# Attention remade: a second, transposed set of scores with the row maximum as extra contraction rows, and operands stacked through DRAM

### What is the reference?

```python
mod = silu(cond) @ ada_w.T + ada_b          # shift, scale, gate; per sequence
h = modulate(layernorm(x), shift, scale)
q, k, v = split_heads(h @ qkv_w.T + qkv_b)
attn = softmax(where(mask, q @ k.T * HD ** -0.5, -1e9))   # causal in block 1
x = x + gate * ((attn @ v) @ proj_w.T + proj_b)
h = modulate(layernorm(x), shift2, scale2)
x = x + gate2 * (gelu(h @ fc1_w.T + fc1_b) @ fc2_w.T + fc2_b)
```

### What does the change do?

Only attention is changed (and the constants that it needs).

- A unit of work is now a "duo": four sequences and four head pairs, 1024 columns in two PSUM banks. A group has 4 duos in place of 8 units.
- Queries and keys hold both heads of a pair at partitions 0 and 64 with their three split parts in 48 rows each (49 with the mask row). The split parts are written to a DRAM tensor and read back in that order, through a ring of four buffers. Before, they went from SBUF to SBUF by DMA, with the other head's rows of the query set to zero.
- Scores are made per head, 64x64, with 48 or 49 contraction rows, 128 matmuls per group in place of 64. They are used for the row maximum alone.
- The maximum is split in two float16 rows times -1/32768, transposed by one matmul, copied by ACT and moved by DMA into two further rows of the query operand; the key operand has 32768 in these rows. A second set of 128 matmuls per group makes the scores less the maximum, transposed. The exponential reads them from PSUM and writes the transposed probabilities. The subtraction, the probabilities' transposes and their copy are gone.
- In block 0 the query's validity is multiplied into the projected queries (`q_mask`) and the mask rows, in place of a scale per sequence in the exponential.
- The values' low part is computed by DVE straight from PSUM, in place of ACT copy, DVE cast and POOL subtraction.
- The fills share two PSUM banks in place of three; both sets of scores and the heads' outputs take two each, with one buffer of each.

Longer removed stretches are left out here; they stand in the listing above.

```diff
 HP = PAIRS // 2
-UG = 2 * TG
+DUOS = TG
+RING = 4
 SLOT = 2 * HD
-MASK_ROW = 3 * SLOT
+MASK_ROW = 3 * HD
+GUARD = 32768.0
...
         self.ht = sb("modulated", [P, 2, 2, KD, GT], F16)
         self.tmp = sb("normed_or_scaled", [P, TG * D], F32)
...
+        self.qb_dram = nc.dram_tensor("query_mask_rows", [SEQS, SEQ], F16, kind="Internal").ap()
+        self.qk_dram = nc.dram_tensor("split_rows", [GROUPS, KD, PAIRS, HD + 1, 4, GT], F16, kind="Internal").ap()
+        self.valid_dram = nc.dram_tensor("valid_rows", [SEQS, SEQ], F16, kind="Internal").ap()
...
-        S_BANK, T_BANK, O_BANK, W_BANK = (0, 1), 2, (4, 7), (3, 5, 6)
+        p32 = m.wm_l[:, :].bitcast(F32).rearrange("p (b n) -> p b n", b=2)
+        pt = m.wm_h[:, :].rearrange("p (b h n) -> p b h n", b=2, h=2)
+        valid = m.pt[:, 0, :, :].rearrange("p b n -> p (b n)").rearrange("p (b n) -> p b n", b=2)
+        MR = 2 * HP * GS
+        mrow = m.pt[0:MR, 1, 0, 0:2 * P].rearrange("p (c n) -> p c n", c=2)
...
+        S_BANK, T_BANK, O_BANK, W_BANK = (0, 1), (2, 3), (4, 5), (6, 7)
         ROWS = MASK_ROW + 1 if masked else MASK_ROW
-        s_centred = sem("centred")
+        ROWS_T = ROWS + 2
...
-        FILL = ((("V0", 0),), (("K1", 1),), (("O1", -1), ("V1", 0)), (("Y0", -1), ("X0", 2), ("X1", 2)),
-                (("Y1", -1),), (("B0", -1), ("B1", -1)), (("Q0", 2), ("O0", 0)), (("Q1", 2), ("K0", 2)))
+        N_STK = 12 * 16
...
+        FILL_A = ((("V0", 0),), (("V1", 0),), (("Y0", -1), ("Y1", -1)), (("B0", -1), ("B1", -1)))
+        FILL_B = ((("O0", -1), ("M1", 0), ("X0", 2), ("X1", 2)), (("O1", -1),),
+                  (("M0", 1), ("K0", 2), ("Q0", 2)), (("K1", 2), ("Q1", 2)))
...
         OFFSET = dict(use for slot in FILL for use in slot)
-        LEAD = [(name, 0) for name in ("X0", "X1", "Q0", "Q1", "K0", "K1")] + \
-               [(name, 1) for name in ("X0", "X1", "Q0", "Q1", "K0")]
-        TAIL = [(name, GROUPS - 1) for name in ("O1", "Y0", "Y1", "B0", "B1")]
...
+            def stack(g, c, r, free):
+                done = 2 * g + c + 1
+                block_of = m.qk_dram[bass.ds(g, 1), c].squeeze(0)
+                def write(t, sem):
+                    sp.dma_start(block_of[:, 0:HD, t:t + 2, :].rearrange("a r t n -> a r (t n)"),
+                                 src[:, c, t:t + 2, :].rearrange("p t n -> p (t n)")).then_inc(sem, 16)
+                def read(st, slot, t, rows=HD):
+                    for par in range(2):
+                        r0 = par * SEQ + slot * HD
+                        sp.dma_start(st[r0:r0 + rows].rearrange("r (a n) -> r a n", a=HP),
+                                     block_of[par * HP:(par + 1) * HP, 0:rows, t, :].rearrange("a r n -> r a n")) \
+                            .then_inc(s_stk[c], 16)
+                last = HD + 1 if masked else HD
+                sp.wait_ge(s_kh, done)
+                sp.wait_ge(s_qh, done)
+                write(Q_HI, s_wh[c])
+                sp.wait_ge(s_kl, done)
+                sp.wait_ge(s_ql, done)
+                write(Q_LO, s_wl[c])
+                free()
+                sp.wait_ge(s_wh[c], 16 * (g + 1))
+                read(q_st[r], 0, Q_HI)
+                read(q_st[r], 1, Q_HI)
+                read(k_st[r], 1, K_HI)
+                read(k_st[r], 2, K_HI, last)
+                sp.wait_ge(s_wl[c], 16 * (g + 1))
...
+                read(q_st[r], 2, Q_LO, last)
+            load_valid(0, 0)
+            load_valid(1, 1)
+            sp.wait_ge(s_guard, 2 * RING)
+            stack(0, 0, 0, lambda: None)
...
-                    stack(s.g + 2, s.parity, UG * s.g + UG)
+                    load_valid(s.g + 2, s.parity)
+                    stack(s.g + 2, 0, here, lambda: sp.wait_ge(s_scores, DUOS * s.g + 5))
+                    stack(s.g + 2, 1, here + 1, lambda: sp.wait_ge(s_scores, DUOS * s.g + 7))
...
             def q_hi(n, w, c):
...
+                if positive(16 * n):
+                    act.wait_ge(s_wh[c], 16 * n)
+                ps = full(w)
+                if masked:
+                    act.wait_ge(s_qm, 2 * n + c + 1)
+                act.activation(src[:, c, Q_HI, :], ps, ACT.Copy).then_inc(s_qh, 1)
+            def k_hi(n, w, c):
+                if positive(16 * n):
+                    act.wait_ge(s_wh[c], 16 * n)
+                act.activation(src[:, c, K_HI, :], full(w), ACT.Identity,
+                               bias=m.vcol("qkv_b", 2 + c) if masked else 0.0).then_inc(s_kh, 1)
+            def max_rows(n, w, c, r):
+                if positive(N_MD * n):
+                    act.wait_ge(s_mdma[c], N_MD * n)
+                act.activation(mrow[:, c, :], full(w)[0:MR, 0:P], ACT.Copy).then_inc(s_mr, 1)
+                act.wait_ge(s_mr, 2 * n + c + 1)
                 for par in range(2):
-                    last = act.activation(v[:, :, par, :], ps, ACT.Copy, scale=m.parmask[:, par:par + 1])
-                last.then_inc(s_qh, 1)
...
+            def v_hi(n, w, h):
+                if positive(DUOS * n - 1 + h):
+                    act.wait_ge(s_out, DUOS * n - 1 + h)
                 ps = full(w).rearrange("p (t a c) -> p t a c", t=2, a=PAIRS)
-                v = v32[:, h].rearrange("p t (a s) c -> p t a s c", s=2)
                 for ab in range(2):
-                    r = slice(ab * SEQ, (ab + 1) * SEQ)
-                    last = act.activation(v[r, :, :, ab, :], ps[r], ACT.Copy)
-                last.then_inc(s_v32, 1)
...
+                    last = act.activation(value_block(h, 0, ab), ps[ab * SEQ:(ab + 1) * SEQ], ACT.Copy)
+                last.then_inc(s_vh, 1)
+            def exp(g, d):
+                n = DUOS * g + d
+                act.wait_ge(s_st, n + 1)
                 if positive(n - 1):
...
+                    act.wait_ge(s_pl, n - 1)
+                out = p32[:, d % 2, :].rearrange("p (u a q) -> p a u q", a=2, q=SEQ)
+                ps = m.psum[:, T_BANK[0]:T_BANK[1] + 1, :].rearrange("p a (u q) -> p a u q", q=SEQ)
+                act.activation(out, ps, ACT.Exp, scale=SM_SCALE).then_inc(s_exp, 1)
+            def probs_hi(g, d):
+                n = DUOS * g + d
+                act.wait_ge(s_exp, n + 1)
+                if positive(n - 1):
+                    act.wait_ge(s_out, n - 1)
+                act.activation(pt[:, d % 2, 0, :], p32[:, d % 2, :], ACT.Copy).then_inc(s_ph, 1)
...
+            def scores(g, d, parity):
+                c, tt = divmod(d, 2)
+                at_hand(N_STK * (g + 1), DUOS * g + d)
+                pe.wait_ge(s_guard, 2 * RING)
+                if tt == 0:
+                    pe.wait_ge(s_stk[c], N_STK * (g + 1))
+                if positive(DUOS * g + d):
+                    pe.wait_ge(s_max, DUOS * g + d)
+                q, k = q_st[2 * parity + c], k_st[2 * parity + c]
+                for i in range(2):
+                    b = m.psum[:, S_BANK[i], :]
+                    if not masked:
+                        pe.matmul(b.rearrange("p (a k) -> p a k", k=SEQ), m.identb[:, :],
+                                  m.causal[:, :].unsqueeze(1).to_broadcast([P, 2 * HP, SEQ]), start=True, stop=False,
+                                  skip_group_check=True)
+                    for p in range(HP):
+                        for ab in range(2):
+                            seq = 4 * tt + 2 * i + ab
+                            c0 = (2 * p + ab) * SEQ
+                            cols = slice(p * GT + seq * SEQ, p * GT + (seq + 1) * SEQ)
+                            for par in range(2):
+                                rows = slice(par * SEQ, par * SEQ + ROWS)
+                                last = pe.matmul(b[par * SEQ:(par + 1) * SEQ, c0:c0 + SEQ], q[rows, cols], k[rows, cols],
+                                                 start=masked, stop=True, skip_group_check=not masked)
+                last.then_inc(s_scores, 1)
+            def scores_t(g, d, parity):
+                c, tt = divmod(d, 2)
+                at_hand(N_MD * (g + 1), DUOS * g + d)
+                pe.wait_ge(s_guard, 2 * RING)
+                if tt == 0:
+                    pe.wait_ge(s_mdma[c], N_MD * (g + 1))
+                if positive(DUOS * g + d):
+                    pe.wait_ge(s_exp, DUOS * g + d)
+                q, k = q_st[2 * parity + c], k_st[2 * parity + c]
                 if not masked:
...
-                                         start=(i == 0), stop=(i == 2))
+                    for par in range(2):
+                        b = m.psum[:, T_BANK[par], :]
+                        pe.matmul(b.rearrange("p (a q) -> p a q", q=SEQ), m.identb[:, :],
+                                  m.causal_t[:, :].unsqueeze(1).to_broadcast([P, 2 * HP, SEQ]), start=True, stop=False,
+                                  skip_group_check=True)
+                for i in range(2):
+                    for p in range(HP):
+                        for ab in range(2):
+                            seq = 4 * tt + 2 * i + ab
```

(158 more changed lines are left out.)

515 lines of the change are left out of this document (206 added, 309 removed).

### What does the profiler show before the change?

How to read it: one execution, slowest core, us unless ns; L and a number is a source line. 1 busy time by engine, 2 the same in 40 slices (tenths; PEclk the granted TensorE clock), 3 DMA queues, 4 the chain that set the end, 5 groups by cost and what they waited for, 6 DMA issues and landing times. The chain is left out here.

```text
span 1830.2 us, 38718 instructions
## 1 busy us (share of the span) xinstructions
PE 1539.6 (84%) x12760; PEld 962.3 (53%) x12760; DVE 1489.8 (81%) x3384; ACT 945.8 (52%) x1707; POOL 823.5 (45%) x688
## 2 busy tenths in 40 slices
PE   4277877877776999999976888888888599999998
PEld 3156665655664444445433566666666344444454
DVE  7668888989896888888865899999999677777775
ACT  2167878787784333333214777777777322333332
POOL 5157676777762411111112787777876311111110
PEclk9689999999998999999997999999999799999999
DMA  8233333242431000000004243243343000000001
GB/s 280 50 74 86 77 80 86 70 94 61 104 76 44 4 1 0 0 0 0 0 1 98 63 101 86 69 102 71 85 93 86 24 12 24 23 23 23 23 23 35
DMA packets 89259, 103.00 MB, mean 56 GB/s; under 512 B 17698, under 2 KB 63588, under 8 KB 89188
## 3 DMA queue, kind: packets, MB, share of 16 engines
q1 hardware_dynamic: 89188, 102.09, 22.3%
HBM read 18.13 MB, written 8.40 MB: 14 GB/s over the span
## 5 line engine op out<-in xcount | busy, mean ns | idle before, releaser
L1437 ACT ACTIVATE stacked_qk<-psum,vectors 128x512 f32<-128x512 f32 x256 | 176.1, 688 | 339.0 <-PE psum L1473 337.0
L1473 PE MATMUL psum<-modulated,mlp_w_hi 128*128 128x512 f16 x1024 | 264.5, 381 | 8.3 <-DVE mlp_w_lo L531 8.3
L1486 PE MATMUL psum<-stacked_qk,mlp_w_hi 128*128 128x512 f16 x1024 | 268.0, 379 | 0.0
L1380 POOL TENSOR_TENSOR normed_or_scaled<-normed_or_scaled,modulation 128x512 f32<-128x512 f32 x64 | 65.8, 1049 | 351.0 <-DVE normed_or_scaled L1551 351.0
L798 POOL TENSOR_TENSOR probs_t<-mlp_w_hi,probs_t 128x512 f16<-128x512 f32 x128 | 148.1, 1157 | 160.1 <-ACT probs_t L889 160.1
L798 POOL TENSOR_TENSOR mlp_w_hi<-mlp_w_hi 128x512 f16<-128x512 f32 x128 | 148.3, 1159 | 95.5 <-ACT mlp_w_hi L889 95.3
L1159 DVE TENSOR_REDUCE row_max<-psum 128x8 f32<-128x512 f32 x256 | 174.9, 683 | 15.7 <-PE psum L999 14.5
L1583 DVE TENSOR_TENSOR stacked_qk<-stacked_qk 128x512 f16<-128x512 f32 x256 | 177.3, 693 | 8.8
L1167 DVE TENSOR_TENSOR scores<-psum,row_max 128x512 f32<-128x512 f32 x256 | 176.4, 689 | 1.0
L1010 PE MATMUL psum<-identity_f,scores 128*128 128x128 f32 x1024 | 158.6, 278 | 20.9 <-ACT scores L873 14.4
L882 ACT ACTIVATE mlp_w_hi<-psum 128x512 f32<-128x512 f32 x256 | 153.1, 598 | 43.4 <-PE psum L1010 40.5
(11 more groups left out here) (157 smaller groups left out, 3322.6 us busy)
## 6 DMA issues: line engine op xcount, KB each, us to landing
stacked_qk<-split_qk SPq DMA_DIRECT2D x384, 128.0 KB, 2.3
stacked_qk<-split_qk SPq DMA_DIRECT2D x384, 64.0 KB, 2.0
x_tokens<-in_x SPq DMA_DIRECT2D x4, 2048.0 KB, 9.3
out_x<-x_tokens SPq DMA_DIRECT2D x16, 512.0 KB, 2.9
split_qk<-in_L_cond_ada_w SPq DMA_DIRECT2D x1, 1536.0 KB, 12.5
stacked_qk<-in_L_cond_Wada SPq DMA_DIRECT2D x2, 768.0 KB, 10.2
split_qk<-in_L_cond_fc_w SPq DMA_DIRECT2D x1, 1024.0 KB, 5.5
stacked_qk<-in_L_cond_fc_w SPq DMA_DIRECT2D x1, 1024.0 KB, 4.8
```

The source lines that it names most:

```text
L1437: act.activation(act32[:, b % NG, :], m.psum[:, b % H_BANKS, :], func, bias=m.vcol(bias1, b), scale=1.0 / MLP_SCALE).then_inc(s_act, 1)
L1473: last = pe.matmul(m.psum[:, b % H_BANKS, :], w_1(w, k, b), m.ht[:, s.parity, h, k, :], start=(i == 0), stop=(i == len(terms) - 1))
L1486: last = pe.matmul(m.psum[:, Y_BANK[fo], :], w_2(w, j, fo), hid[:, h, j, :], start=(j == 0 and i == 0), stop=(j == JM - 1 and i == 2))
```

### What were the times without the change?

| what | value |
|---|---|
| median of three runs | 1828.5 us (1827.85 to 1832.78) |
| the profiled execution, its span | 1830.2 us |
| PE busy | 1539.6 us (84%), 12760 matmuls |
| DVE busy | 1489.8 us (81%), 3384 instructions |
| ACT busy | 945.8 us (52%), 1707 instructions |
| POOL busy | 823.5 us (45%), 688 instructions |
| DMA | 103.00 MB in 89259 packets |
| stretch 90 to 500 us (attention of block 0) | DVE 352.01, PE 323.42, ACT 313.88, POOL 294.43 us of 410 |
| stretch 1000 to 1400 us (attention of block 1) | DVE 368.65, PE 338.65, POOL 302.29, ACT 294.22 us of 400 |

### What was expected?

Attention was taken as bound by VectorE before and TensorE after; near 2.8 us gained on each of 32 groups, 90 us, against perhaps 5 us more at the start, gave 1742 us, range 1665 to 1830.

### Did it help?

New time over old: 1.2474, so slower.

| kernel | median, us | runs |
|---|---|---|
| before | 1828.5 | 1827.85 to 1832.78 |
| after | 2282.9 | 2279.97 to 2287.35 |

The ratio is 1.2474, with a 95% interval of 1.2452 to 1.2496: 454 us slower. The forecast was 1742 us.

What follows compares the result with a forecast made beforehand.

Steps and rivals of the forecast that it cites:

- VectorE was the bound and would fall to about 22 us per group: Attention: VectorE's 28.6 us per group of 8 units become about 22, by dropped subtractions, half the query splits and paired units.
- small steps: Small VectorE work on the maxima, part of the 2.5 to 3 us per group that VectorE was to gain.
- 256 small matmuls would cost 7.4 us per group: TensorE, attention: 256 small matmuls added per group at 29 ns each, less if the array's two halves overlap.
- the rival given for the slow side: Small matmuls overlap nothing and pay for array shape changes, two fill banks serialise: 29.5 us per group, 1860 us; slower: 0.16.
- TensorE would be the bound with short waits, a period of 25.5 to 26 us: Attention: TensorE's pitches sum to 22 to 24 us per group; with waits 25.5 to 26, gaining near 2.8 us.
- The round trip through DRAM has over a slot of slack: Attention operands: their write to DRAM and read back should stay off the path, with over a slot to spare.
- Two fill banks in place of three: Attention: two banks for 16 fills, named among TensorE's waits and, as serialising projection, masking and splits, in the slow case.
- The start: Start of the kernel: more small DMAs cost perhaps 5 us.

### Why was the prediction wrong?

The main cause of the 454 us is that TensorE, which works in a fixed order, now stands in loops that run through other engines and transfers, and that its clock falls when it stands. A group takes 13.9 us more in block 0 and 11.5 us more in block 1 (43.1 for 29.2, 39.4 for 27.9). TensorE's waits grew by 10.4 and 4.8 us of that; the rest is TensorE's own time, by the estimate below most of it the lower clock. Two loops account for 269 us: with the maximum's way left out (not split, transposed, moved or subtracted) and the operands read from rows written long before (so that 14 of 16 groups score group 0's queries and keys), the kernel took 2014 us in place of 2283. The largest wait is at the transposition of the split row maxima, 215.4 us in 64 waits. Keeping the maxima, but splitting them at once and putting their transposition in the score bank that they were read from, where no fill waits, together with the old rows, took the time to 2059 us.

- **VectorE was the bound and would fall to about 22 us per group: the level right, the fall not.** It was busy 217.78 us of 400 in block 0 and 194.60 of 350 in block 1, that is 23.5 and 21.9 us of a group of 43.1 and 39.4. Before, it was busy 266.64 and 280.51 of 300 us, 26.0 and 26.1 us per group. So it fell by 2.5 and 4.2 us and not by 6 to 6.5: the forecast started from the whole period, 28.6 us, as if VectorE were never idle (busy is the time in which it had an instruction; the durations of its instructions, which overlap a little, add up to more). And the 128x32 scaling of the maxima, counted among small steps, took 1.13 us in the mean, 2.3 us per group. An engine that was the bound and becomes free gives its time back only if the next one can run at its own pace.
- **256 small matmuls would cost 7.4 us per group: too dear, and not what failed.** At the full clock, 32 of the first kind took 0.63 us and 32 of the transposed kind 0.31 us in block 0, so 256 take 4 x (0.63 + 0.31) = 3.8 us; in block 1 it was 0.74 and 0.38 us, 4.5 in all. The fear that small matmuls overlap nothing, the rival given for the slow side, is refuted by these pitches; its other half, the serial fill banks, was real. That rival's time, 1860 us, was too low as well.
- **TensorE would be the bound with short waits, a period of 25.5 to 26 us: this is the step that failed.** The waits were named, the one for the maxima behind VectorE's normalisation among them, and sized at 2 to 4 us together. In block 0 the waits listed for TensorE add up to 209 us between 130 and 680 us, 38% of the time, so 16.3 of 43.1 us per group; in block 1 to 134 us between 1270 and 1850 us, 23%, so 9.1 of 39.4 us. Before, they were 5.9 and 4.3 us. A wait of this kind is the length of everything that the other engine has in its queue ahead of the awaited result. For the maxima it was: values' low part, waiting in turn for ScalarE; a scaling held by GpSimd; reciprocal; normalisation. Their order could be read from the diff.
- **The clock was not in the sum at all.** It was taken as full, as it was before (0.96 and 0.99 in the attention blocks). After the change it was 0.77 and 0.83. Around one wait it was 1.00, then 0.68, then 0.50. TensorE's time without listed waits (the period less the waits) rose from 23.3 to 26.8 us per group in block 0 and from 23.6 to 30.3 in block 1. At the full clock its work changed much less. In block 0 scores and transposes took 5.4 us per group before and take 3.8 now. In block 1, with the causal mask, they took 8 x 0.88 us per group (1202.10 to 1202.98 us in the timeline before) and take 4 x 2.29 us (1517.62 to 1519.91 us in the one after), 2.1 us more, since the mask's wide matmuls are doubled. The two small transpositions of the maxima are 0.5 us. What is left is 4 to 5 us per group in both blocks, some 140 us of the whole. That is an estimate of what the clock costs, by subtraction; no run changed the clock alone.
- **"The round trip through DRAM has over a slot of slack": false in block 0.** With all transfers kept, but reads that wait for no write of their group, block 0 fell from 43.1 to 37.5 us per group and block 1 stayed. The prediction gave no sum for the slack. The queue has a write, a landing of 4.2 us, 12 reads over 10 us, a second write and 12 more reads, and then the validity row on which the next masking depends: 43.9 us from one group's write to the next, with no slack in them. In block 1, without masking and with quicker reads (12 in 5.7 to 7.0 us), the queue has time left.
- **Two fill banks in place of three** were named as a danger and given no term of their own. The kernel before with this alone took 1913 us, 84 us or 4.5% more. How much of the change's time it makes up isn't shown, since no bank is free in it for a third.
- **The start** was put at 5 us and took 15.7 us. **The stretches behind the last maximum** had no term and grew by 44 us.

With both loops removed, 4.8 us per group in block 0 and 4.1 in block 1 remain. In block 0 the queue that moves the operands was then issuing for 32.7 of 33.9 us, so by that trace its transfers themselves set the pace; no run took transfers away to confirm it. In block 1 listed waits of 4.8 us per group are left, 4.3 before, and TensorE's work, with the doubled mask matmuls, is longer by 2.1 us by the sum above; the clock, 0.92 in that stretch, may be what is left. This is an argument and not a result, and so is any share of the two fill banks, whose waits are among the 4.8 us.

The same slowdown appears twice in different dress. Moving only the split of the maxima to the front gave 56 us of the hoped 190 to 300: the wait moved to the reader of the fill bank two places before. Taking out the maxima altogether helped block 1 by 7.9 us per group and block 0 by 0.8, since in block 0 the queue's loop alone still took 42.3 us.

### What carries over to other kernels?

When a change relieves the bounding engine, write down for the next one every wait in its fixed order, with the other engines' queues ahead of the awaited result, and add the slower clock for TensorE's work behind each long stand (here the clock was 0.50 after a stand of 4.9 us and through the next, of 5.7 us). Place a small dependent matmul (a transposition of a statistic) well behind the work that makes its input, give it a bank that no slow reader shares (the score bank that it depends on will do), and put the small vector instructions that feed it first. A transfer queue is an engine too: sum its writes, landings and reads over a whole period before calling a round trip hidden, and its bare issuing too (here 33 of 34 us once nothing else held it).

### What did the runs show that was not expected?

- 64x64 matmuls on quarters of the array had a pitch below that of a 128-wide one with 64 columns (29 ns before, eight in 0.23 us). Timeline of the kernel after, TensorE at the full clock:

```profile
415.89 0.45 PE L1081 MATMUL psum<-stacked_qk 51*64 51x64 f16 x32
416.20 0.69 PE L1053 MATMUL psum<-stacked_qk 49*64 49x64 f16 x32
...
430.88 0.69 PE L1053 MATMUL psum<-stacked_qk 49*64 49x64 f16 x32 [0.84 <-issue]
431.51 0.66 PE L1137 MATMUL psum<-identity_f,gated 128*128 128x128 f32 x4
```

  L1081 takes 0.31 us for 32, 10 ns each; L1053 0.63 us, 20 ns each. L1081's neighbours write two PSUM banks, L1053's neighbours the two halves of one. The Trainium skill, "TensorEngine Tiling (Array Packing)", "Restrictions and Gotchas", says that different row tiles cannot access the same PSUM bank at once; the factor of two is in line with it. But L1081 also goes through all four quarters of the array in turn and L1053 through two, which could give the same factor. No run changed the bank or the quarters alone, so the reason stays open.
- A VectorE instruction of 32 columns between SBUF tiles took 0.17 us alone and up to 1.90 us when GpSimd was in an instruction of 2.1 us, ending with it (443.32 + 1.85 against 443.02 + 2.12). The Trainium skill, "SBUF — State Buffer", "Who interferes with whom", has both engines share a port pair that one holds for a whole instruction; the trace agrees, the two ends lying 0.03 us apart.
